# Every second one-hot of a DLRM tower compares with a row number from SBUF in place of one from PSUM

## The chip, the cores and the metric

One Trainium2 chip, one of its cores. The metric is the device time of one execution in microseconds (us): lower is better. The kernel before was run three times; its median is 387.64 us.

## What is computed

A recommendation tower over 2048 samples: 26 embedding rows of 128 numbers are looked up per sample, the 27 vectors (with the dense one) are multiplied with each other, and the 351 products go with the dense features through three layers.

```python
def reference(r_dense_features, ids, tbl_0, ..., tbl_25, W_top1, b_top1, W_top2, b_top2, W_top3):
    def _L0_rec_ref(dense_features, sparse_features):
        combined = jnp.concatenate([dense_features[:, None, :], sparse_features], axis=1)
        interactions = jnp.einsum('bfd,bgd->bfg', combined, combined)
        interactions_flat = interactions[:, _IU0, _IU1]          # the pairs i < j
        return jnp.concatenate([dense_features, interactions_flat], axis=1)
    e = jnp.stack([tbl_0[ids[:, 0]], ..., tbl_25[ids[:, 25]]], axis=1)
    z = _L0_rec_ref(r_dense_features, e)
    h = jnp.concatenate([z, r_dense_features], axis=1)
    h = jnp.maximum(h @ W_top1 + b_top1, 0.0)
    h = jnp.maximum(h @ W_top2 + b_top2, 0.0)
    return h @ W_top3
```

## The kernel before

The samples go in 16 tiles of 128, and two tiles make a chunk of 256 (`CHUNKS` = 8). There are two ways to an embedding row.

**Gathered tables** (`GATHERED`, 17 of the 26). GpSimd issues one indirect DMA per table and tile, 272 in all (L434), which brings 128 rows into `rows`. They come in five units per tile (4, 4, 3, 3 and 3 tables), and `rows` is a ring of five units: GpSimd issues unit n once TensorE has transposed unit n-5 (`unit_ready`). TensorE waits for the gathers of a unit to land (`gathered`), transposes them into `unit_ps` (L447), and ScalarE copies them to `emb` (L582). Units are numbered 0 to 79 here.

**Picked tables** (`PICKED`, 9 small ones in 5 turns; four turns have two tables, the last has one). Their tables sit in SBUF as `halves`, split into a high and a low part, and a row is picked by a matmul with a one-hot matrix (L481, into `turn_ps`). A table lies in 8 or 10 parts of 128 rows, and each part needs one one-hot for the 256 samples of the chunk. So a chunk has 44 picks (`PICK_ITEMS`; 34 of them with two tables and 10 with one), and as many one-hots. VectorE builds them in `build_one_hot`: it compares the ids of the chunk (`ids_sb`, int32 in SBUF) with the row number that each partition holds for this part. In chunk 0 this is a `tensor_scalar` with the operand `row_sb` in SBUF (L691). From chunk 1 on it is a `tensor_tensor` whose second input is the same column, copied once to PSUM (`row_ps` in `row_bank`, L755) and broadcast over the samples (L694). `one_hot` is a ring of four: VectorE builds one-hot i when pick i-4 is done (`one_hot_used`), and TensorE waits for each one-hot (`one_hot_ready`).

Every engine walks the same list, `schedule()`. Per tile it has the Gram products of the tile before (L464) and, for every second tile, 14 picks and the three layers of an earlier chunk (`mlp_item`, L532); for the tiles between, 30 picks: 4, then the Gram products, then 26 in one stretch, with the units spread between by columns of work. The 26 picks are 16 with two tables (4 matmuls each) and 10 with one (2 matmuls each). Seven tiles have that stretch (t = 2, 4, ... 14). VectorE also splits the pairs that come back from DRAM into a high and a low part (`split_pairs`, L717 and L719), and in the first chunk the tables (`split_table`, L700).

After the last unit (79) TensorE has only the Gram products of the last tile and the layers of the last two spans left, which take their inputs from there.

Of the kernel before, what the change touches and what calls it, by code (L numbers as in the profile page):

```python
# [174 lines left out]
def build(nc, gathered_ids, picked_ids, x_t, x_p, tables, w_pairs, w_dense_a, w_dense_b, b1, w2, b2, w3, eye, row_of, out):  # L175
# [7 lines left out]
    with ExitStack() as ctx:  # L183
# [494 lines left out]
        def _(dve):  # L678
            def build_one_hot(i):
                c, n = divmod(i, PICKS)  # L680
                turn, part = PICK_ITEMS[n]
                of_turn, parts = TURNS[turn]
                slot = (NT * c + turn) % ID_SLOTS
                if part == 0:
                    dve.wait_ge(ids_in[slot], 16 * ((NT * c + turn) // ID_SLOTS + 1))
                if i >= RING:
                    dve.wait_ge(one_hot_used, i + 1 - RING)
                size = len(of_turn) * CHUNK
                at = PART_KINDS.index(parts) * max(PART_KINDS) + part
                if c == 0:  # L690
                    nc.vector.tensor_scalar(one_hot[:, i % RING, 0:size], ids_sb[:, slot, 0:size],  # L691
                                            row_sb[:, at:at + 1], None, ALU.is_equal).then_inc(one_hot_ready, 1)
                else:
                    nc.vector.tensor_tensor(one_hot[:, i % RING, 0:size], ids_sb[:, slot, 0:size],  # L694
                                            row_ps[:, at:at + 1].broadcast_to([P, size]),
                                            ALU.is_equal).then_inc(one_hot_ready, 1)
# [60 lines left out]
            for event in events:  # L757
                for i in one_hots_at(event):
                    build_one_hot(i)
                if event[0] == "table":  # L760
                    split_table(event[1])
                elif event[0] == "weights":
                    split_weights()
                elif event[0] == "pairs":
                    split_pairs(*event[1:])
                elif event == ("unit", 0, 0):
                    for i in range(RING):
                        build_one_hot(i)
                elif event == ("mlp", LAST_Q - 1, (ACCS - 1, LAST_K[ACCS - 1])):
                    take_results(LAST_Q - 1)  # L770
                elif event[0] == "mlp" and event[1] == LAST_Q and event[2][1] == LAST_K[event[2][0]]:
                    take_mid(event[2][0])
                elif event == ("sums", PAIR_TILES - 1):
                    take_last_sum(1)
                    take_last_sum(3)
                elif event == ("mlp", LAST_Q + 1, (ACCS - 2, LAST_K[ACCS - 2])):
                    take_last_second()
# [68 lines left out]
```

## Time and profile before

| | us |
|---|---|
| three runs | 387.39, 387.64, 388.36 |
| the profiled execution, whole | 390.14 |
| its span, first to last instruction | 388.3 |
| PE busy (matmuls) | 352.4 (91%) |
| POOL busy (issuing gathers) | 264.8 (68%) |
| DVE busy | 226.3 (58%) |

The span is from the first to the last instruction that the profile shows; 1.8 us of the execution lie around it. PE is TensorE, DVE VectorE, ACT ScalarE, POOL GpSimd, SP SyncE. A busy share is an average, and it leaves out time in which an engine's own front end prepares its next instruction; "issue" in a wait names time in which the engine waited for nothing that the profile shows. The profiled execution took 2.5 us more than the median run.

### The profile page before, as it was taken

The numbers are of one execution on the slowest core, as the hardware profiler recorded it, in microseconds if no ns is written. First come the engines' busy times: TensorE is split into PE (matmuls) and PEld (weight loads), VectorE is DVE, ScalarE is ACT, GpSimd is POOL, SyncE is SP. The second block draws the span as 40 slices with busy tenths as digits, with TensorE's granted clock in tenths as the row PEclk, the third lists the DMA queues.
The fourth block names the chain that finished last, engine by engine and source line by source line (L and its number), as shares of the span: only waits on it lengthen the run. The fifth ranks groups of instructions, "written<-read, shape, count | busy, mean of one in ns | idle before, by whom it ended". The sixth has DMA issues, their size and how long they took to land.

```text
span 388.3 us, 9759 instructions
## 1 busy us (share of the span) xinstructions
PE 352.4 (91%) x4144; PEld 328.0 (84%) x4144; DVE 226.3 (58%) x432; ACT 137.5 (35%) x302; POOL 264.8 (68%) x276
## 2 busy tenths in 40 slices
PE   0568857999999999999999999999979999988987
PEld 0568757998989998999899998999879998977886
DVE  2697955594359735793559535963558535920221
ACT  3244222423342434343442435243432435243201
POOL 6788777777777777777777777777777777770000
PEclk9998996999999999999999999999998999999986
DMA  7899332865337462969266724755285832634300
GB/s 182 258 321 242 119 124 67 104 171 108 113 78 179 128 114 66 152 157 109 62 139 161 123 80 76 193 119 106 66 161 143 96 83 64 161 98 85 48 22 0
DMA packets 63365, 47.35 MB, mean 122 GB/s; under 512 B 41733, under 2 KB 57317, under 8 KB 63322
## 3 DMA queue, kind: packets, MB, share of 16 engines
q1 hardware_dynamic: 52360, 28.52, 37.0%
q0 software_dynamic: 8704, 17.84, 16.7%
q10 hardware_dynamic: 2258, 0.37, 0.6%
q8 instruction: 33, 0.54, 0.6%
q14 instruction: 10, 0.08, 0.1%
HBM read 39.33 MB, written 7.36 MB: 120 GB/s over the span
## 4 chain that ended last, share of the span: by engine, by line
PE 81%; SPq 5%; DMA 4%; issue 4%; DVE 3%; ACT 2%
PE turn_ps L481 36%; PE mlp_ps L532 22%; PE gram_ps L464 14%; PE unit_ps L447 8%; DMA stage<-tbl 2%; SPq L338 2%; SPq L295 1%; DVE one_hot L691 1%; DVE halves L700 1%; DMA raw_pairs<-gram_scratch 1%; DMA gram_scratch<-stage 1%; SPq L291 1%; ACT halves L653 1%; PE turn_ps L551 1%; PE unit_ps L551 0%
## 5 line engine op out<-in xcount | busy, mean ns | idle before, releaser
L434 POOL DMA_INDIRECT rows<-tbl,index x272 | 264.6, 973 | 84.9 <-issue 81.1
L694 DVE TENSOR_TENSOR one_hot<-ids_sb,row_bank 128x512 fp32r<-128x512 int32 (+1 forms) x308 | 171.5, 622 | 102.3 <-PE turn_ps L481 101.7
L481 PE MATMUL turn_ps<-one_hot,halves 128*128 128x256 f32 x1248 | 182.9, 300 | 15.5 <-issue 8.9
L481 PEld LDWEIGHTS turn_ps<-one_hot,halves 128*128 128x128 f32 x1248 | 165.5, 196 | 21.1 <-issue 9.7
L582 ACT COPY emb<-unit_ps 128x384 f32<-128x384 f32 (+1 forms) x80 | 45.8, 573 | 52.2 <-PE unit_ps L447 50.2
L464 PE MATMUL gram_ps<-emb 128*54 128x54 f32 x2048 | 58.5, 214 | 2.3 <-ACT emb L582 0.9
L464 PEld LDWEIGHTS gram_ps<-emb 128*54 128x54 f32 x2048 | 54.2, 130 | 7.5 <-issue 3.3
L447 PE MATMUL unit_ps<-eye_sb,rows 128*128 128x128 f32 x272 | 45.1, 282 | 12.5 <-DMA rows<-tbl,index 12.5
L615 ACT COPY emb<-turn_ps 128x256 f32<-128x256 f32 (+1 forms) x80 | 25.9, 383 | 63.4 <-PE turn_ps L481 63.4
L532 PE MATMUL mlp_ps<-pairs,wp 117*128 117x256 f32 (+1 forms) x288 | 47.2, 303 | 0.9 <-DVE pairs L719 0.9
L447 PEld LDWEIGHTS unit_ps<-eye_sb,rows 128*128 128x128 f32 x272 | 31.9, 143 | 16.9 <-issue 15.1
L600 ACT COPY stage<-gram_ps 118x432 f32<-118x432 f32 x64 | 33.1, 520 | 36.1 <-PE gram_ps L464 32.1
L532 PE MATMUL mlp_ps<-hidden,w_sb 128*128 128x256 f32 (+3 forms) x180 | 40.8, 371 | 2.0 <-DVE hidden L723 1.0
L532 PEld LDWEIGHTS mlp_ps<-pairs,wp 117*128 117x128 f32 x288 | 39.0, 190 | 3.2 <-DVE pairs L719 1.5
L532 PEld LDWEIGHTS mlp_ps<-hidden,w_sb 128*128 128x128 f32 (+1 forms) x180 | 27.9, 181 | 8.0 <-issue 0.8
L640 ACT ACTIVATE hidden<-mlp_ps,b_sb 128x256 f32<-128x256 f32 x28 | 13.3, 476 | 36.7 <-PE mlp_ps L532 36.7
L691 DVE TENSOR_SCALAR one_hot<-ids_sb,row_sb 128x512 fp32r<-128x512 int32 (+1 forms) x44 | 18.4, 469 | 3.7 <-PE turn_ps L481 3.5
L532 PE MATMUL mlp_ps<-x_mlp,wx_sb 128*128 128x256 f32 (+1 forms) x64 | 18.6, 371 | 0.0
L700 DVE TENSOR_TENSOR halves<-stage,halves 128x1024 fp32r<-128x1024 f32 (+1 forms) x7 | 8.9, 1277 | 7.5 <-ACT halves L653 7.5
L717 DVE CAST pairs<-raw_pairs 117x256 fp32r<-117x256 f32 (+1 forms) x27 | 7.6, 280 | 9.0 <-DMA raw_pairs<-gram_scratch 8.5
L644 ACT ACTIVATE hidden<-mlp_ps,b_sb 128x256 f32<-128x256 f32 x14 | 6.6, 474 | 15.8 <-PE mlp_ps L532 15.8
L719 DVE TENSOR_TENSOR pairs<-raw_pairs,pairs 117x256 fp32r<-117x256 f32 (+1 forms) x27 | 10.7, 397 | 0.9
(37 smaller groups left out, 59.4 us busy)
## 6 DMA issues: line engine op xcount, KB each, us to landing
ids_sb<-picked_ids SPq DMA_DIRECT2D x32, 256.0 KB, 8.2
gram_scratch<-stage SPq DMA_DIRECT2D x28, 182.2 KB
rows<-tbl,index POOLq DMA_INDIRECT x272
stage<-tbl SPq DMA_DIRECT2D x6, 512.0 KB, 8.7
raw_pairs<-gram_scratch SPq DMA_DIRECT2D x21, 117.0 KB
emb<-tbl SPq DMA_DIRECT2D x2, 640.0 KB, 10.6
gram_scratch<-stage SPq DMA_DIRECT2D x28, 42.2 KB
x_tile<-x_t SPq DMA_DIRECT2D x16, 64.0 KB
```

What stands on the lines that cost most here:

```text
L434: nc.gpsimd.indirect_dma_start(out=rows[:, n % ROW_SLOTS, a, :], out_offset=None, in_=tables[f], in_offset=bass.IndirectOffsetOnAxis(ap=in ...
L447: last = nc.tensor.transpose(unit_ps[:, a * TILE:(a + 1) * TILE], rows[:, n % ROW_SLOTS, a, :], eye_sb[:, :])
L464: last = nc.tensor.matmul(gram_ps[n % 2][h * STRIP:h * STRIP + STRIP_COLS, a * STRIP_COLS:(a + 1) * STRIP_COLS], some, some, start=True, s ...
L481: last = nc.tensor.matmul(turn_ps[(NT * c + turn) % 2][:, a * CHUNK:(a + 1) * CHUNK], halves[:, half, at:at + DIM], one_hot[:, (PICKS * c ...
L532: last = nc.tensor.matmul(o, lhs, rhs, start=(k == 0 and i == 0), stop=(k == LAST_K[acc] and i == len(pieces) - 1))
L582: nc.scalar.copy(emb_place(t, PLACE[UNITS[u][0]], size), unit_ps[:, 0:size * TILE].rearrange("d (f q s) -> d f q s", f=size, s=IN_STRIP)). ...
L600: nc.scalar.copy(to[0:USED_ROWS, :, :, q0:q0 + BATCH_GROUPS], gram_ps[n % 2][0:USED_ROWS, 0:BATCH_GROUPS * STRIP_COLS].rearrange("r (q g m ...
L615: last = nc.scalar.copy(emb_place(CHUNK_TILES * c + j, place, size), src[:, :, j])
L640: nc.scalar.activation(h1[:, acc, 0:n], src[:, 0:n], ACT.Relu, bias=b1_sb[:, acc:acc + 1]).then_inc(mlp_taken, 1)
L691: nc.vector.tensor_scalar(one_hot[:, i % RING, 0:size], ids_sb[:, slot, 0:size], row_sb[:, at:at + 1], None, ALU.is_equal).then_inc(one_ho ...
L694: nc.vector.tensor_tensor(one_hot[:, i % RING, 0:size], ids_sb[:, slot, 0:size], row_ps[:, at:at + 1].broadcast_to([P, size]), ALU.is_equa ...
L700: nc.vector.tensor_tensor(table_half(1, n), raw_tables[n], table_half(0, n).bitcast(F32), ALU.subtract).then_inc(low_split, 1)
```

## The change

In `build_one_hot`, one-hots of odd parts use the `tensor_scalar` with `row_sb` in all chunks, where before only those of chunk 0 did. The order of all instructions stays as it is, on every engine.

```diff
@@ build_one_hot
                 size = len(of_turn) * CHUNK
                 at = PART_KINDS.index(parts) * max(PART_KINDS) + part
-                if c == 0:
+                if c == 0 or part % 2:
                     nc.vector.tensor_scalar(one_hot[:, i % RING, 0:size], ids_sb[:, slot, 0:size],
                                             row_sb[:, at:at + 1], None, ALU.is_equal).then_inc(one_hot_ready, 1)
                 else:
```

All turns have an even number of parts, so the two forms alternate without a break. On VectorE, before, from the last one-hots of chunk 0 on:

```order
L691 TENSOR_SCALAR one_hot<-ids_sb,row_sb 128x512 x2
L691 TENSOR_SCALAR one_hot<-ids_sb,row_sb 128x256 x10
L694 TENSOR_TENSOR one_hot<-ids_sb,row_bank 128x512 x4
L705 TENSOR_TENSOR wx_sb<-wx_sb,emb 128x512
L707 CAST wp<-hidden 117x1536
L709 TENSOR_TENSOR wp<-hidden,wp 117x1536
L694 TENSOR_TENSOR one_hot<-ids_sb,row_bank 128x512 x30
L694 TENSOR_TENSOR one_hot<-ids_sb,row_bank 128x256 x10
```

The same place on VectorE after the change:

```order
L691 TENSOR_SCALAR one_hot<-ids_sb,row_sb 128x512 x2
L691 TENSOR_SCALAR one_hot<-ids_sb,row_sb 128x256 x10
L694 TENSOR_TENSOR one_hot<-ids_sb,row_bank 128x512
L691 TENSOR_SCALAR one_hot<-ids_sb,row_sb 128x512
L694 TENSOR_TENSOR one_hot<-ids_sb,row_bank 128x512
L691 TENSOR_SCALAR one_hot<-ids_sb,row_sb 128x512
L705 TENSOR_TENSOR wx_sb<-wx_sb,emb 128x512
L707 CAST wp<-hidden 117x1536
L709 TENSOR_TENSOR wp<-hidden,wp 117x1536
L694 TENSOR_TENSOR one_hot<-ids_sb,row_bank 128x512
L691 TENSOR_SCALAR one_hot<-ids_sb,row_sb 128x512
L694 TENSOR_TENSOR one_hot<-ids_sb,row_bank 128x512
```

Nothing moved: of 44 one-hots of a chunk 22 changed their form (17 of two tables, 512 columns; 5 of one table, 256 columns), which is 154 in chunks 1 to 7: 119 of 512 columns and 35 of 256.

## Rows read from the trace of the kernel before

**Rows 1.** The page, part 1: busy us (share of span) xinstructions.
```profile
PE 352.4 (91%) x4144; PEld 328.0 (84%) x4144; DVE 226.3 (58%) x432; ACT 137.5 (35%) x302; POOL 264.8 (68%) x276
```

**Rows 2.** Waits, whole span: engine tile line, waited for: us, times, longest.
```profile
DVE one_hot L694 <- PE turn_ps L481: 101.7, 54, 6.3
POOL rows L434 <- issue: 81.1, 266, 0.3
PE unit_ps L447 <- DMA rows<-tbl,index: 12.5, 1, 12.5
PE turn_ps L481 <- issue: 8.9, 2, 6.4
```

**Rows 3.** Groups by line and form: xcount | busy us, mean ns | idle before.
```profile
L434 POOL DMA_INDIRECT rows<-tbl,index x272 | 264.6, 973 | 84.9 <-issue 81.1 <-DMA index<-gathered_ids 2.3 <-PE unit_ps L447 1.5
L694 DVE TENSOR_TENSOR one_hot<-ids_sb,row_bank 128x512 fp32r<-128x512 int32 x238 | 148.0, 682 | 101.4 <-PE turn_ps L481 101.1 <-issue 0.2
L694 DVE TENSOR_TENSOR one_hot<-ids_sb,row_bank 128x256 fp32r<-128x256 int32 x70 | 24.5, 416 | 0.9 <-PE turn_ps L481 0.6
L691 DVE TENSOR_SCALAR one_hot<-ids_sb,row_sb 128x512 fp32r<-128x512 int32 x34 | 15.2, 494 | 3.5 <-PE turn_ps L481 3.5
L691 DVE TENSOR_SCALAR one_hot<-ids_sb,row_sb 128x256 fp32r<-128x256 int32 x10 | 3.2, 382 | 0.1
```

**Rows 4.** Chain that ended last, one stretch of 26 picks: start us, us, what.
```profile
199.71 3.35 PE turn_ps L481 x28
203.06 0.33 PE unit_ps L447 x3
203.39 3.71 PE turn_ps L481 x28
207.09 0.33 PE unit_ps L447 x3
207.42 3.48 PE turn_ps L481 x24
210.90 0.33 PE unit_ps L447 x3
211.23 1.10 PE turn_ps L481 x8
```

**Rows 5.** Timeline of VectorE in the same stretch: start us, us, instructions merged.
```profile
200.23 13.70 DVE L694 TENSOR_TENSOR one_hot<-ids_sb,row_bank 128x512 fp32r<-128x512 int32 x27 [0.23 <-PE turn_ps L481]
```

**Rows 6.** Timeline at the end: last gather, last unit, last instruction.
```profile
349.03 0.94 POOL L434 DMA_INDIRECT rows<-tbl,index  x1 [0.30 <-issue]
...
357.95 0.49 PE L447 MATMUL unit_ps<-eye_sb,rows 128*128 128x128 f32 x3
...
386.58 0.26 ACT L629 COPY emb<-mlp_ps 1x128 f32<-1x128 f32 x1 [2.60 <-PE mlp_ps L532]
```

**Rows 7.** DMA queue of the gathers in 352.0:352.6 us: packets, MB, share.
```profile
q0 software_dynamic: 1, 0.00, 0.3%
```

**Rows 8.** POOL issuing gathers, by stretch: us, busy (xcount), PEclk, DMA share, GB/s.
```profile
2.70:43.80 41.10, 32.51 (x28) 0.96 0.88 252
85.00:343.00 258.00, 195.23 (x207) 0.99 0.56 117
```

**Rows 9.** Timeline, first chunk: gathers, and the SBUF compares beside them.
```profile
33.60 0.97 POOL L434 DMA_INDIRECT rows<-tbl,index  x1 [0.30 <-issue]
34.88 1.28 POOL L434 DMA_INDIRECT rows<-tbl,index  x1 [0.30 <-issue]
...
33.53 3.30 DVE L691 TENSOR_SCALAR one_hot<-ids_sb,row_sb 128x512 fp32r<-128x512 int32 x8
```

**Rows 10.** POOL around the six gathers stretched beside SBUF compares alone; columns as in Rows 8.
```profile
sum 8.00, POOL 7.33; mean POOL 1.22
```

## The prediction

> **What bounds the kernel now.** I read the shares first: TensorE is busy 91% of the span, GpSimd 68%, VectorE 58% [rows 1]. That names TensorE, but a share of 68% can hide a full engine, so the waits come next. GpSimd's idle time is 266 pieces of "issue" of at most 0.3 us, with 81.1 us in total, against 1.5 us of waiting for TensorE [rows 2, 3]. A gather of 0.94 us and 0.30 us of issue make 1.25 us, and 207 of them fill 258 us without a break [rows 6, 8]. So **GpSimd is full** from its first gather to its last at 349.97 us; its ring never holds it back. TensorE waits for a landed gather only once, at the very start (12.5 us) [rows 2]. There are two chains of nearly the same length, and TensorE's is the later one. How much later is read at the end: the last gather is issued at 349.03 + 0.94 = 349.97, its last packet starts moving between 352.0 and 352.6 (one packet of that queue is left in this window) [rows 7], say 352.4; TensorE transposes its unit at 357.95 [rows 6]. **The slack of the gathers is 357.95 - 352.4 = 5.6 us.** From 357.95 to the end of the span at 388.3 nothing depends on GpSimd any more.
>
> **What the change takes away.** VectorE mostly waits for TensorE (101.7 us [rows 2]), but not in the stretches of 26 picks. There it runs 27 compares in 13.70 us back to back [rows 5]. TensorE shows "busy" and no wait, yet its pace gives it away: 28 matmuls took 3.35 us, then 3.71, then 24 took 3.48 and 8 took 1.10 [rows 4]. At the first pace (0.1196 us each) these would be 3.35, 2.87 and 0.96, so it loses 0.36 + 0.61 + 0.14 = 1.1 us there, once the ring of four one-hots is used up. A compare with PSUM takes 148.0/238 = 0.62 us of VectorE (512 columns) or 24.5/70 = 0.35 (256); one with SBUF 15.2/34 = 0.45 or 3.2/10 = 0.32 [rows 3]. The 27 compares of a stretch (17 of 512 columns and 10 of 256) become 9 x 0.62 + 8 x 0.45 + 5 x 0.35 + 5 x 0.32 = 12.5 us, where TensorE needs 88 x 0.1196 + 3 x 0.33 = 11.5 and starts with the 1.1 us lead that 13.7 against 12.6 shows now. That suffices: the 1.1 us go, in seven stretches, **7.8 us off TensorE's chain**. Outside the stretches VectorE waits anyway, and the shorter compares bring nothing.
>
> **What of it can arrive.** TensorE can come forward only until the gathers stop it, and that is 5.6 us before the last unit. Even with GpSimd untouched the profiled execution would end at 390.14 - 5.6 = 384.6 us, and not at 382.3.
>
> **What the change adds.** The compare with SBUF slows the gathers. In the first chunk, where all compares have this form, 28 gathers fill 41.10 us, later 207 fill 258 [rows 8]: 1.47 us against 1.25, an excess of 6.1 us. Part of it belongs to the splits of the tables (L700), which read two tensors from SBUF and are not touched. Six gathers of that stretch took 7.33 us with only SBUF compares beside their start, so 7.33 - 6 x 0.943 = 1.67 us over their normal time (195.23/207 = 0.943) [rows 8, 10]; one of them is 34.88, with 1.28 us [rows 9]. The gather at 33.60 had a compare beside all of it and took 0.97 [rows 9]. I read this so: a compare holds the gather up only if it was running when the gather starts, for the rest of the compare, at most 0.34 us. With some 0.03 us for each of five others, 44 compares cost 1.8 us, nearly all of it by the 34 long ones: 0.05 us each. Cross-check from lengths: a compare of 0.49 us [rows 3] meets the start of a gather, one in 1.25 us, in some 3 of 10 cases, and costs 0.17 us on average then: 0.05. So chunks 1 to 7 give 119 x 0.05 = 6.0 us, and the 35 short ones, which did 0.03 us in ten, 0.1 to 0.6. **GpSimd's chain becomes 6.3 us longer.** Bounds: below, nothing, if the compares never meet a start (they are paced by TensorE and not by GpSimd); above, the whole excess of the first chunk laid on its 44 compares, 6.1/44 x 154 = 21 us. I take the value from the six gathers, since only compares stand beside them, and from half to one and a half times that is well possible.
>
> The Trainium skill, "SBUF — State Buffer", section "Who interferes with whom", speaks against this change: a VectorE instruction in a mode that uses both its ports and a GpSimd instruction exclude each other for the whole instruction, and tensor_scalar can enter that mode while tensor_tensor cannot. That there is such an exclusion, the trace agrees: 1.28 us beside 0.94 [rows 9]. That it holds for the whole instruction, it does not: a compare would then wait out a gather of 0.94 us, and its mean is 0.49, and the gather at 33.60 would not have finished in 0.97 beneath a row of compares.
>
> **The sum.** TensorE's chain: 390.14 - 7.8 = 382.3. GpSimd's: 384.6 + 6.3 = 390.9. The later one decides: **390.9 us**, with the last gather issued at 356.3, landed at 358.7, and the end 30 us behind its transposes as now. Against the profiled execution that is 0.8 us more, against the median of 387.64 it is 3.3 us more (0.8%). The two differ by 2.5 us, and the profiled one has a pause of TensorE in the middle of its picks (8.9 us in two pieces of "issue" [rows 2]) that lies on TensorE's chain and not on GpSimd's. If the timed runs lack part of such pauses, TensorE's chain is shorter in them, and GpSimd's, which now sets the end, is not. So I do not take the 2.5 us off. If instead everything is slower under the profile, the median would be 388.4.
>
> A measurement of this kernel tells about 0.3% (1.2 us) from no change: faster is under 386.5, slower over 388.8.
>
> **Rivals.**
> The first is that the compares do not hold up the gathers, since they start at other times. For it: the pieces of the picks are paced by TensorE, and most of the 34 long compares passed without harm in the first chunk. Against it: the gathers run free of TensorE, so over 154 compares all positions should come up. It gives 384.6 us, the slack of 5.6 us taken up, and with up to 1.9 us of delay it stays faster than 386.5. This is the case on the other side, and its point of decision is 1.9 us of delay. Chance 0.18.
> The second is a delay between, 1.9 to 4.2 us, or a profile that slows both chains alike: 386.5 to 388.8, no change. Chance 0.22.
> The third is that the price is that of the whole first chunk, 0.14 us for each compare: 384.6 + 21 = 406 us. For it: a gather takes its delays from whatever reads beside it. Against it: the largest delays there stand beside L700. Chance 0.05, within the slower ones.
> The fourth is that the waits for gathers cost clock. The engine's clock was granted in full over nearly all of the later stretch [rows 8]. If the waits before the last units bring it down, the last part runs longer by one or two us: 392 to 393. It lies in the slower ones too, 0.10.
> The last is that the port is held once for the gather itself, so that compares lose as much as gathers, VectorE gets no faster, and TensorE keeps its chain. The end is then 390 to 391 again, as GpSimd's chain sets it. 0.05.
>
> **Numbers.** The forecast's own case (delay of 4.2 to 10 us, 388.8 to 394.6) has 0.40. Slower together: 0.40 + 0.05 + 0.10 + 0.05 = 0.60; same 0.22; faster 0.18. The range from 385.5 to 394.6 leaves out the 406 and the part of the first rival with hardly any delay, together under 0.2.
>
> **What would show it.** Right: the gathers' busy time rises from 264.6 to some 271 us with the number of gathers as it is, the last one starts near 355.3 instead of 349.03; TensorE waits for DMA in front of L447 in many units, first where the gathers land late; VectorE's busy time falls by 119 x 0.17 + 35 x 0.03, some 21 us; the stretch of picks has its 28 matmuls at 3.35 us each time. Wrong: gathers that keep 0.944 us and 349.03 (first rival), or waits for gathers that stay absent while the time rises (then VectorE or the clock is the cause). The prediction also falls if 0.30 us of issue between gathers changes, which I have held fixed.

## The result and the profile after

| | before | after |
|---|---|---|
| median of 20 runs | 388.14 | 393.77 |
| lowest and highest | 385.02 to 392.48 | 387.19 to 401.36 |
| the profiled execution, whole | 390.14 | 394.32 |
| its span | 388.3 | 392.5 |

All times are in us. The changed kernel is slower: the ratio is 1.0083, with a 95% interval of 1.0048 to 1.0119. The forecast was 390.9, 0.84% over the median of before. Ratios here are of undisturbed runs alone (of the changed kernel 9 of the 20, up to 392.54) against the kernel before measured beside them, medians are over all runs of a kernel, and so the two do not always move alike: the medians above differ by 1.45%.

The page of the changed kernel, part 1 (busy us, share of the span, instructions):

```profile
PE 350.0 (89%) x4144; PEld 326.4 (83%) x4144; DVE 205.7 (52%) x432; ACT 138.1 (35%) x302; POOL 274.2 (70%) x276
```

Against [rows 1] VectorE works 20.6 us less and GpSimd 9.4 us more. Its waits over the whole span (engine, tile, line, waited for: us, times, longest):

```profile
POOL rows L434 <- issue: 79.2, 260, 0.3
...
PE unit_ps L447 <- DMA rows<-tbl,index: 17.5, 5, 11.5
```

Its groups by line and form (xcount | busy us, mean ns | idle before):

```profile
L434 POOL DMA_INDIRECT rows<-tbl,index x272 | 273.9, 1007 | 85.0 <-issue 79.2 <-PE unit_ps L447 3.4 <-DMA index<-gathered_ids 2.4
...
L694 DVE TENSOR_TENSOR one_hot<-ids_sb,row_bank 128x512 fp32r<-128x512 int32 x119 | 81.1, 681 | 90.2 <-PE turn_ps L481 90.0
L691 DVE TENSOR_SCALAR one_hot<-ids_sb,row_sb 128x512 fp32r<-128x512 int32 x153 | 75.2, 502 | 33.8 <-PE turn_ps L481 33.4
```

The gathers took 264.6 us of GpSimd [rows 3] and take 273.9, with the same idle time between them (84.9 before, 85.0 now). The 3.4 us that the line puts down to TensorE are 11 pieces of 0.30 us, each as long as a piece of issue, so the ring holds nothing back: GpSimd was full and still is. Its windows (us, busy, granted clock, DMA share, GB/s) show where the time is added:

```profile
2.70:43.80 41.10, 32.65 (x28) 0.92 0.96 253
85.00:343.00 258.00, 196.87 (x201) 0.99 0.55 114
```

For the gathers, the first chunk, which the change leaves alone, is as it was; TensorE's granted clock there was 0.92 and not 0.96 [rows 8], which comes up again below. Behind it 201 gathers fit into the 258 us where 207 did [rows 8], 0.979 us each in place of 0.943.

TensorE now waits for gathers five times. The first, 11.5 us, is the old one at the start; the other four make 6.0 us. Timeline of TensorE, the first and the last of the four (the others are at 185.74, with 0.85 us, and at 207.23, with 1.58):

```profile
163.17 0.55 PE L447 MATMUL unit_ps<-eye_sb,rows 128*128 128x128 f32 x3 [1.56 <-DMA rows<-tbl,index]
...
250.54 0.55 PE L447 MATMUL unit_ps<-eye_sb,rows 128*128 128x128 f32 x3 [2.01 <-DMA rows<-tbl,index]
```

And the chain that ended last, two stretches of picks (start us, us, what), the first from its second group of 28 matmuls on. In the first no gather is late, in the second one is:

```profile
120.59 3.35 PE turn_ps L481 x28
...
124.26 3.49 PE turn_ps L481 x24
...
128.08 1.03 PE turn_ps L481 x8
...
197.61 9.58 DMA rows<-tbl,index
...
207.23 0.55 PE unit_ps L447 x3
207.78 3.37 PE turn_ps L481 x28
```

The second group of 28 went from 3.71 to 3.35, as forecast; the 24 stayed at 3.49. In the second stretch the chain leaves TensorE and goes through a gather whose rows landed 9.58 us after its issue. Its timeline at the end, GpSimd's last gather and unit 79:

```profile
358.40 0.94 POOL L434 DMA_INDIRECT rows<-tbl,index  x1 [0.30 <-issue]
...
362.12 0.49 PE L447 MATMUL unit_ps<-eye_sb,rows 128*128 128x128 f32 x3
```

The last gather is issued 9.4 us later than in [rows 6] and unit 79 is 4.2 us later, which is the whole difference of the spans. The distance between the two fell from 8.0 to 2.8 us.

Not all of the 4.2 us can come from the change. Unit 4 is transposed before the first changed compare runs (at 46.12). Timeline, before and after:

```profile
41.60 0.49 PE L447 MATMUL unit_ps<-eye_sb,rows 128*128 128x128 f32 x3
```

```profile
43.03 0.49 PE L447 MATMUL unit_ps<-eye_sb,rows 128*128 128x128 f32 x3
```

So 1.4 us were there already, in the window where the granted clock was 0.92, and 2.7 us came behind it.

### The profile page after: what moved, and what is told of

It reads as the page before. It is cut to its first block, busy times and chain, and to the rows that moved or that the text cites. A ratio compares the mean times of both kernels' runs of the same rounds, so it can differ in the third digit from the quotient of the medians.

```text
span 392.5 us, 9759 instructions
## 1 busy us (share of the span) xinstructions
PE 350.0 (89%) x4144; PEld 326.4 (83%) x4144; DVE 205.7 (52%) x432; ACT 138.1 (35%) x302; POOL 274.2 (70%) x276
## 4 chain that ended last, share of the span: by engine, by line
PE 58%; DMA 12%; POOL 11%; SPq 7%; issue 7%; DVE 3%; ACT 2%
PE turn_ps L481 23%; PE mlp_ps L532 18%; POOL rows L434 11%; PE gram_ps L464 9%; PE unit_ps L447 6%; DMA rows<-tbl,index 5%; DMA emb<-tbl 3%; DMA raw_pairs<-gram_scratch 2%; DMA gram_scratch<-stage 2%; SPq L295 2%; SPq L291 2%; SPq L338 2%; DVE one_hot L691 1%; PE turn_ps L551 1%; SPq L332 1%
## 5 line engine op out<-in xcount | busy, mean ns | idle before, releaser
L434 POOL DMA_INDIRECT rows<-tbl,index x272 | 273.9, 1007 | 85.0 <-issue 79.2
L481 PE MATMUL turn_ps<-one_hot,halves 128*128 128x256 f32 x1248 | 179.5, 298 | 17.2 <-issue 8.8
L481 PEld LDWEIGHTS turn_ps<-one_hot,halves 128*128 128x128 f32 x1248 | 163.6, 197 | 21.1 <-issue 9.6
L694 DVE TENSOR_TENSOR one_hot<-ids_sb,row_bank 128x512 fp32r<-128x512 int32 (+1 forms) x154 | 95.5, 620 | 91.0 <-PE turn_ps L481 90.0
L691 DVE TENSOR_SCALAR one_hot<-ids_sb,row_sb 128x512 fp32r<-128x512 int32 (+1 forms) x198 | 91.1, 471 | 36.6 <-PE turn_ps L481 36.0
L532 PE MATMUL mlp_ps<-pairs,wp 117*128 117x256 f32 (+1 forms) x288 | 47.7, 304 | 1.5 <-DVE pairs L719 1.4
L532 PEld LDWEIGHTS mlp_ps<-pairs,wp 117*128 117x128 f32 x288 | 39.2, 191 | 4.1 <-DVE pairs L719 2.5
L532 PE MATMUL mlp_ps<-hidden,w_sb 128*128 128x256 f32 (+3 forms) x180 | 40.7, 371 | 2.0 <-DVE hidden L723 1.0
L532 PEld LDWEIGHTS mlp_ps<-hidden,w_sb 128*128 128x128 f32 (+1 forms) x180 | 27.9, 181 | 7.9 <-issue 0.8
L532 PE MATMUL mlp_ps<-x_mlp,wx_sb 128*128 128x256 f32 (+1 forms) x64 | 18.6, 371 | 0.0
L719 DVE TENSOR_TENSOR pairs<-raw_pairs,pairs 117x256 fp32r<-117x256 f32 (+1 forms) x27 | 10.7, 395 | 0.9
```

Source lines behind the costliest of these rows:

```text
L434: nc.gpsimd.indirect_dma_start(out=rows[:, n % ROW_SLOTS, a, :], out_offset=None, in_=tables[f], in_offset=bass.IndirectOffsetOnAxis(ap=in ...
L481: last = nc.tensor.matmul(turn_ps[(NT * c + turn) % 2][:, a * CHUNK:(a + 1) * CHUNK], halves[:, half, at:at + DIM], one_hot[:, (PICKS * c ...
L532: last = nc.tensor.matmul(o, lhs, rhs, start=(k == 0 and i == 0), stop=(k == LAST_K[acc] and i == len(pieces) - 1))
L719: nc.vector.tensor_tensor(pairs[:, 1, k, col:col + n], whole, high.bitcast(F32), ALU.subtract).then_inc(pairs_split, 1)
```

## The experiments

The theory: the compares with SBUF hold up a full GpSimd, and its gathers then hold TensorE; without that TensorE would gain. Below, "unit 79" is the start of its transposes in the profiled execution, "last gather" the end of its issue. "Units 4 to 79" is the time between the starts of these two units' transposes, which leaves out what differs before the first changed compare (ring7 changes that part too). The gathers' busy time of the relieved kernels is left out, since they have fewer gathers.

| kernel | ratio to before (95%) | median | gathers busy | last gather | unit 79 | units 4 to 79 | span |
|---|---|---|---|---|---|---|---|
| before | 1 | 388.14 | 264.6 | 349.97 | 357.95 | 316.3 | 388.3 |
| changed | 1.0083 (1.0048 to 1.0119) | 393.77 | 273.9 | 359.34 | 362.12 | 319.1 | 392.5 |
| changed, again | 1.0106 (1.0022 to 1.0191) | 393.51 | 273.1 | 358.52 | 363.13 | 321.4 | 392.5 |
| relief_before | 1.0029 (0.9977 to 1.0080) | 388.37 | - | 347.46 | 360.67 | 316.8 | 386.8 |
| relief_after | 0.9961 (0.9894 to 1.0028) | 386.90 | - | 344.01 | 357.11 | 313.7 | 386.2 |
| all_sbuf | 1.0284 (1.0155 to 1.0413) | 398.65 | 277.2 | 362.68 | 367.04 | 325.2 | 397.4 |
| odd_two_sbuf | 1.0266 (1.0180 to 1.0352) | 395.36 | 274.1 | 359.53 | 362.85 | 320.6 | 389.0 |
| odd_scalar_psum | 1.0102 (1.0043 to 1.0161) | 389.94 | 270.2 | 355.66 | 360.67 | 318.9 | 386.8 |
| small_ids_before | 0.9970 (0.9902 to 1.0039) | 384.88 | 264.1 | 349.35 | 353.88 | 310.4 | 383.3 |
| small_ids_after | 1.0208 (1.0120 to 1.0295) | 391.96 | 274.6 | 360.05 | 362.28 | 319.4 | 388.4 |
| ring7 | 1.0051 (0.9986 to 1.0116) | 388.71 | 273.3 | 358.65 | 363.68 | - | 393.1 |
| ring7_late | 1.0003 (0.9954 to 1.0052) | 387.00 | 265.1 | 350.43 | 356.05 | 314.1 | 386.1 |
| relief_ring7_late | 0.9901 (0.9845 to 0.9958) | 383.56 | - | 340.12 | 352.88 | 310.7 | 382.0 |

One warning for the reader of this table: from unit 79 to the end of the span, where the work is the same in all, it is 30.4 us before and after the change, 26.1 in relief_before, odd_scalar_psum and small_ids_after, 26.2 in odd_two_sbuf and 29.1 to 30.4 in the others. Windows of that part, before and relief_before (us, busy of PE, PEld, DVE, ACT, POOL, granted clock, DMA share, GB/s):

```profile
357.95:388.30 30.35, 24.89 (x264) 22.23 (x262) 6.41 (x23) 4.48 (x11) 0.00 (x0) 0.83 0.14 25
```

```profile
360.67:386.80 26.13, 20.63 (x264) 18.21 (x262) 6.41 (x23) 4.48 (x11) 0.00 (x0) 1.00 0.17 29
```

The four profiles with 26.1 or 26.2 us were granted 1.00 there, the others 0.81 to 0.88, and the whole difference is TensorE's busy time. It goes with no edit: before and after the change both had 0.83. So spans of single profiles differ by up to 4 us by the clock of their end, and between two profiles the column of units 4 to 79 is the one to compare.

**1 and 2: GpSimd relieved.** From tile 1 on, units gather 3, 3, 3, 3 and 2 tables and not 4, 4, 3, 3 and 3; TensorE still transposes all of `rows`, the left out ones with the values of an earlier tile, and it waits only for the gathers that are left. That leaves out 45 of the 272 gathers and nothing else, in both kernels. The first kernel is the one before with it, the second the changed one.

```diff
+FRESH = [3, 3, 3, 3, 2]
...
-                    for a, f in enumerate(unit):
+                    for a, f in enumerate(unit[:FRESH[u]] if t else unit):
```

> The kernel before with 45 of the 272 gathers left out: from the second tile on, 3, 3, 3, 3 and 2 tables are fetched per unit instead of 4, 4, 3, 3 and 3, and the old rows are used in their place, so the output is not the reference's; TensorE's work is the same. Theory (two chains, TensorE's is the later one before the change): GpSimd's chain gets some 56 us shorter, the time stays at that of the kernel before within 0.5%, and GpSimd starts to wait for TensorE. Rival (the gathers already cost TensorE time that no wait shows): some us faster.

> The changed kernel with the same 45 gathers left out. Theory (the change shortens TensorE's chain by 7.8 us and lengthens only GpSimd's, which now has room): about 7.8 us, 2%, faster than the kernel before, with the 28 matmuls of the stretches at 3.35 us and no wait for gathers; the gathers are still stretched. Rival (the change slows something other than the gathers, or VectorE never held TensorE up): no faster than relief_before, or as slow as the changed kernel.

Waits of relief_before, then of relief_after: GpSimd now waits for TensorE, where its issue was nearly all it waited for [rows 2].

```profile
POOL rows L435 <- PE unit_ps L448: 68.1, 44, 4.2
```

```profile
POOL rows L435 <- PE unit_ps L448: 56.8, 42, 3.5
```

The chain of relief_before in one stretch from its second group of 28 on, and that of relief_after in the same:

```profile
164.26 3.70 PE turn_ps L482 x28
...
168.28 3.47 PE turn_ps L482 x24
...
172.08 1.10 PE turn_ps L482 x8
```

```profile
162.27 3.35 PE turn_ps L482 x28
...
165.95 3.23 PE turn_ps L482 x24
...
169.50 1.03 PE turn_ps L482 x8
```

The relief moves the kernel before by nothing that can be measured (316.8 us from unit 4 to 79, where it was 316.3), so its gathers bound nothing. It takes the changed kernel from 393.77 to 386.90. The interval of relief_after ends at 1.0028, under the 1.0048 at which that of the changed kernel begins. **The 0.8% are the gathers' doing**, and without them the change is no loss: 0.9961/1.0029 = 0.993, with intervals that overlap. In the traces unit 79 comes 3.6 us sooner than in relief_before, of which 3.1 lie behind unit 4 and 2.6 from the first stretch on. The gain is there but small: 0.35 + 0.24 + 0.07 = 0.66 us in this stretch and not 1.1, and nothing near the 7.8 us that were expected.

**3: all compares with SBUF.** `if c == 0:` of the kernel before becomes `if True:`, 308 compares changed in place of 154.

> Every one-hot of every chunk compares with the operand in SBUF: 308 of them in chunks 1 to 7 where the change has 154. Theory (each such compare costs GpSimd 0.06 us, 9.3 us over 154, and GpSimd's chain sets the end): gathers busy 264.6 + 308 x 0.06 = 283 us, the time some 9 us over that of the changed kernel. Rival (the price saturates, since a gather can be held up only once): busy 276 to 279 us and 2 to 4 us over the changed kernel. Rival (gathers are not the cause): as fast as the changed kernel or faster, since VectorE is faster.

Groups of all_sbuf by form, and its wait for gathers:

```profile
L434 POOL DMA_INDIRECT rows<-tbl,index x272 | 277.2, 1019 | 85.1 <-issue 79.6 <-PE unit_ps L447 3.0 <-DMA index<-gathered_ids 2.4
...
L691 DVE TENSOR_SCALAR one_hot<-ids_sb,row_sb 128x512 fp32r<-128x512 int32 x272 | 129.9, 511 | 136.4 <-PE turn_ps L481 133.8 <-issue 1.5
```

```profile
PE unit_ps L447 <- DMA rows<-tbl,index: 23.1, 6, 11.4
```

Twice as many compares add 12.6 us to the gathers and not 18.6, so the price is not a fixed sum per compare; the busy time is that of the first rival. The median still rises by 4.9 us over the changed kernel, between the 9 us of the theory and the 2 to 4 of that rival: TensorE waits 11.7 us for gathers beside the first wait, where it was 6.0.

**4 and 5: which part of the new form does it.** Odd parts with a `tensor_tensor` whose second input is the same column in SBUF (both inputs from SBUF, and not the fast form, as `tensor_scalar` is called here for its shorter time); and odd parts with a `tensor_scalar` whose operand is the column in PSUM (fast form, one input from SBUF).

```diff
+                elif part % 2:
+                    nc.vector.tensor_tensor(one_hot[:, i % RING, 0:size], ids_sb[:, slot, 0:size],
+                                            row_sb[:, at:at + 1].broadcast_to([P, size]),
+                                            ALU.is_equal).then_inc(one_hot_ready, 1)
```

```diff
-                if c == 0:
+                if c and part % 2:
+                    nc.vector.tensor_scalar(one_hot[:, i % RING, 0:size], ids_sb[:, slot, 0:size],
+                                            row_ps[:, at:at + 1], None, ALU.is_equal).then_inc(one_hot_ready, 1)
+                elif c == 0:
```

> As the change, but the odd one-hots use tensor_tensor with the row number broadcast from SBUF: the compare is as long as that with PSUM, 0.68 us, and reads two tensors from SBUF. Theory (what holds a gather up at its start is a second stream that VectorE reads from SBUF, whatever the instruction, as L700 did in the first chunk): gathers are held up for the rest of a 0.68 us compare, 0.58 x 0.58 / 2 / 1.25 = 0.13 us each, 154 x 0.12 = 18 us more, time above 400 us. Rival (only the faster mode of tensor_scalar does it): gathers busy 265 us and the time of the kernel before.

> As the change, but the tensor_scalar of the odd one-hots takes its row number from PSUM; only the ids come from SBUF. It tells whether the operand in SBUF or the fast form of the compare holds up the gathers. Theory (the fast form streams the ids themselves through the second port): compares of 0.50 us and gathers busy some 274 us as with the change, the same time as the change. Rival (the operand in SBUF is the second stream): gathers busy 265 us with compares as fast, and the time of the kernel before or some 3 us less.

Groups by form of odd_two_sbuf, then of odd_scalar_psum:

```profile
L434 POOL DMA_INDIRECT rows<-tbl,index x272 | 274.1, 1008 | 85.0 <-issue 80.8 <-DMA index<-gathered_ids 2.4 <-PE unit_ps L447 1.8
...
L694 DVE TENSOR_TENSOR one_hot<-ids_sb,row_sb 128x512 fp32r<-128x512 int32 x119 | 81.9, 688 | 28.2 <-PE turn_ps L481 28.2
```

```profile
L434 POOL DMA_INDIRECT rows<-tbl,index x272 | 270.2, 993 | 85.0 <-issue 80.5 <-DMA index<-gathered_ids 2.4 <-PE unit_ps L447 2.1
...
L691 DVE TENSOR_SCALAR one_hot<-ids_sb,row_bank 128x512 fp32r<-128x512 int32 x119 | 67.3, 565 | 31.2 <-PE turn_ps L481 31.2
```

Both hold the gathers up, and neither in the measure that was expected. Two inputs from SBUF add 9.5 us and not 18, about as much as the change, while the compare stays at 0.69 us: all of the loss and nothing of the gain. By its ratio of 1.0266 it is the slower of the two kernels; units 4 to 79, with 320.6 against 319.1 us, and the medians tell them apart by only 1.5 and 1.6 us.

The fast form with its operand in PSUM adds 5.6 us. By the rows of the traces 1.3 of them lie in the first chunk, where nothing is changed, and some 2.8 in gathers that met a changed compare, where these made 7.5 in the changed kernel. Its mean of 0.565 us is a mixture. Of the 119 compares of 512 columns 61 took 0.48 or 0.49 us, as the compare with SBUF does undisturbed; 23 took 0.73 or 0.74, and they started 0.45 to 0.46 us into a gather. Timeline, one such gather and its compare:

```profile
160.84 0.94 POOL L434 DMA_INDIRECT rows<-tbl,index  x1 [0.30 <-issue]
161.30 0.73 DVE L691 TENSOR_SCALAR one_hot<-ids_sb,row_bank 128x512 fp32r<-128x512 int32 x1
```

In the changed kernel the compares at that place took 0.47 us and the gather 1.05 to 1.06: the same two meet, and the other one waits. That only the kernel before leaves the gathers nearly alone (one input from SBUF, no fast form) is what these two show.

**6 and 7: the loads of ids.** In the trace of the change the late gathers land while the loads of `ids_sb` run (two are issued at 196.37, the gather that lands 9.58 us later at 197.61). From the twelfth on, these loads go to 16 of the 128 partitions; the one-hots of the others are then built from old ids, and the rest of the kernel is whole.

```diff
-                sp.dma_start(ids_sb[:, n % ID_SLOTS, 0:(n1 - n0) * CHUNK].rearrange("p (a m) -> p a m", m=CHUNK),
-                             picked_ids_c[c][n0:n1].unsqueeze(0).broadcast_to([P, n1 - n0, CHUNK])
+                p = P if n < 11 else 16
+                sp.dma_start(ids_sb[0:p, n % ID_SLOTS, 0:(n1 - n0) * CHUNK].rearrange("p (a m) -> p a m", m=CHUNK),
+                             picked_ids_c[c][n0:n1].unsqueeze(0).broadcast_to([p, n1 - n0, CHUNK])
```

> The kernel before with the loads of ids cut to 16 of 128 partitions from chunk 2 on (the rest keeps old ids, so the output is not the reference's); they go on the same DMA engines as the gathers and each moves 256 KB. Theory (before, no gather that lands late costs anything): the time of the kernel before within 0.5%.

> The changed kernel with the same cut in the loads of ids. Theory (TensorE's three pauses of 1.7 to 2.2 us are gathers that are stretched and land 5 to 7 us late behind the loads of ids): the pauses go, the gathers stay at 274 us busy, and the time falls by some 4 to 6 us below that of the changed kernel, near the kernel before. Rival (the last gather alone sets the end, as predicted): as slow as the changed kernel within 1 us.

Of small_ids_after the wait for gathers, and the end in its timeline:

```profile
PE unit_ps L448 <- DMA rows<-tbl,index: 20.6, 11, 11.3
```

```profile
359.11 0.94 POOL L435 DMA_INDIRECT rows<-tbl,index  x1 [0.30 <-issue]
...
362.28 0.49 PE L448 MATMUL unit_ps<-eye_sb,rows 128*128 128x128 f32 x3
```

For the kernel before, the ratio of 0.9970 is within the 0.5% of the theory. For the changed one my expectation fell. The landings did get shorter: on the chain of small_ids_after they take 3.14 to 4.75 us. But the pauses did not go: there are ten of them, 9.3 us in all, and unit 79 comes at 362.28, where it came at 362.12. With small loads the kernel before has its unit 79 already at 353.88, with the last gather at 349.35; the change moves the gathers 10.7 us and unit 79 8.4 us, all but the 2.3 us by which their distance could shrink (4.5 to 2.2). So the late landings beside loads decide where TensorE waits, and **the pace of GpSimd decides how much**. That is the chain of the prediction's sum, seen here without the cover of the loads; it costs 7.1 us by the medians and 9.0 between units 4 and 79. It is no clean cut on the gathers, though: TensorE itself got faster with small loads (310.4 us between these units, not 316.3), in part since a pause of "issue" near 290 us, 2.49 us before the change and 2.32 after, is missing in both. Why that pause goes is not shown.

**8 to 10: a longer ring in place of a faster compare.** If TensorE loses time in the stretches only since the four one-hots run out, seven buffers give it back with the old compare. ring7 sets `RING = 7` in the kernel before.

> The kernel before with seven one-hots in the ring in place of four, all compares as before. TensorE's loss in the seven stretches (0.36 + 0.61 + 0.14 us) should go, since VectorE enters them three compares (1.8 us) further ahead, and the gathers keep 0.94 us. Theory (the change fails only by the gathers): some 5 us faster than the kernel before, 1.2%, held there by the gathers, with pauses of TensorE where they land late. Rival (TensorE's loss is something else than the ring): the time of the kernel before, and 3.71 and 3.48 us in the stretches as now.

Its chain in the first stretch, and the timeline of GpSimd and VectorE in the first chunk:

```profile
123.11 3.35 PE turn_ps L481 x28
...
126.78 3.35 PE turn_ps L481 x28
...
130.45 2.87 PE turn_ps L481 x24
...
133.65 0.95 PE turn_ps L481 x8
```

```profile
29.70 6.59 POOL L434 DMA_INDIRECT rows<-tbl,index  x1 [0.30 <-issue]
...
29.97 2.36 DVE L700 TENSOR_TENSOR halves<-stage,halves 128x1024 fp32r<-128x1024 f32 x2
32.24 3.92 DVE L691 TENSOR_SCALAR one_hot<-ids_sb,row_sb 128x512 fp32r<-128x512 int32 x10
```

The stretch does run at 3.35, 3.35, 2.87 and 0.95, the numbers that the prediction worked out for a TensorE that never lacks a one-hot. But the gathers became 8.7 us longer although no compare of the later chunks changed, and all of it lies in the first chunk: with more buffers VectorE ran its work there without a break, and one gather stood still for 6.59 us beside it. The ratio of 1.0051 is no gain. So ring7_late lets the first chunk run four ahead and only the rest seven, and relief_ring7_late adds the relief of experiments 1 and 2 (the same gathers are left out).

```diff
-RING = 4
+RING = 7
+FIRST = 4
...
-                if i >= RING:
-                    dve.wait_ge(one_hot_used, i + 1 - RING)
+                lead = FIRST if i < PICKS + FIRST else RING
+                if i >= lead:
+                    dve.wait_ge(one_hot_used, i + 1 - lead)
```

> The kernel before with seven one-hots in the ring from chunk 1 on, and a lead of four as before in chunk 0, so that VectorE does not run without a pause beside the first gathers; all compares as before. Theory (the first chunk cost the deeper ring its gain): no gather over 2.5 us, gathers busy 265 us, the 24 and 8 matmuls of the stretches in 2.88 and 1.0 us, TensorE's chain 7 us shorter, the end held by the gathers some 5 us (1.2%) below the kernel before. Rival (as ring7): no gain, with TensorE waiting for gathers.

> The same ring with the 45 gathers left out as in relief_before (the output is not the reference's). It measures the whole loss of TensorE in the stretches, of which relief_after got back 3 us. Theory: 7 us (1.8%) below the kernel before, and 4 us below relief_after. Rival (the ring is not the loss): as relief_after or slower.

The waits for pairs in ring7_late (PE before L532 had 0.9 us of them in the kernel before):

```profile
DVE pairs L723 <- DMA raw_pairs<-gram_scratch: 9.4, 5, 4.2
...
PE mlp_ps L537 <- DVE pairs L725: 2.6, 4, 1.0
```

The gathers are back at 265.1 us and most stretches are some 1 us shorter, yet unit 79 comes only 1.9 us sooner and the ratio is 1.0003, where 1.2% were expected: part of the gain turns into waits for pairs that return from DRAM, 1.7 us more than before, and one late gather costs 1.0. With the gathers relieved too, unit 79 is at 352.88, 7.8 us before relief_before (6.1 of it behind unit 4), and the ratio is 0.9901. So even the whole 1.1 us per stretch is worth about 4 us of time against the kernel before, where 7 were expected, and only on a GpSimd with room. No kernel here that computes everything is measurably faster than the one before.

**11: the changed kernel again.**

> The changed kernel once more, on the chip and beside the runs of this job. Theory: 0.5 to 1.2% slower than the kernel before, gathers busy 272 to 276 us.

It repeats: 1.0106, the gathers busy for 273.1 us, with last gather and unit 79 within about 1 us of the first profile, and this time three late waits, 7.0 us in all, beside the one at the start.

## Why the prediction was right, and where its steps missed

**GpSimd is full: right.** 84.9 and 85.0 us of idle time before the gathers in the two kernels, in pieces of 0.30, and every added us of busy time moved the last gather by one: +9.3 and +9.4. The 0.30 us that I held fixed stayed.

**What a compare costs the gathers: right in kind, short in size.** The price of a compare was to be 0.05 us (0.041 over all 154), and with all of the 9.3 us laid on the 154 it was 0.060. Counted over the rows of the two traces, 45 gathers began under a compare of 512 columns and lost 5.5 us, where the forecast had 6.0; the picture was right for these. Timeline of the changed kernel, gathers and compares in one stretch:

```profile
158.78 0.49 DVE L691 TENSOR_SCALAR one_hot<-ids_sb,row_sb 128x512 fp32r<-128x512 int32 x1 [0.23 <-PE turn_ps L481]
158.89 1.20 POOL L434 DMA_INDIRECT rows<-tbl,index  x1 [0.30 <-issue]
...
160.39 0.94 POOL L434 DMA_INDIRECT rows<-tbl,index  x1 [0.31 <-issue]
160.88 0.70 DVE L691 TENSOR_SCALAR one_hot<-ids_sb,row_sb 128x512 fp32r<-128x512 int32 x1
...
161.64 1.06 POOL L434 DMA_INDIRECT rows<-tbl,index  x1 [0.30 <-issue]
162.10 0.47 DVE L691 TENSOR_SCALAR one_hot<-ids_sb,row_sb 128x512 fp32r<-128x512 int32 x1
```

The gather at 158.89 began under a compare and took 0.26 us more, the one at 160.39 began free and took 0.94. What I had not counted is the third: it began free too and took 1.06, with a compare that started 0.46 us into it. 59 gathers had a compare start within them and lost 1.95 us in all, 0.11 us each for those met at this place and nothing for most others. So the compares made some 7.5 us. The other 1.8 of the 9.3 come from gathers that began under other instructions of VectorE (L705, L709, L719) more often than before, which no term of the forecast held.

The compare at 160.88 took 0.70 us, 0.2 more than its mean: VectorE is held as well. It ended at 161.58, 0.25 us after its gather (161.33). So did every compare of 512 columns that was stretched by a gather already running, within 0.02 us, 25 in the changed kernel and 47 in odd_scalar_psum; those that started in the first 0.43 us of a gather took 0.47 to 0.49 and were not held at all. I read this so: a compare meets the gather only with its last 0.25 us, and these wait for the gather's end. My last rival, that compares lose as much as gathers, is refuted by the mean of 0.502.

On this point the Trainium skill, "SBUF — State Buffer", section "Who interferes with whom", says that a VectorE instruction with two inputs from SBUF contends with a GpSimd instruction that reads SBUF. The run agrees: odd_two_sbuf added 9.5 us to the gathers, without the fast form. The same section lets whoever issued first keep the shared ports for its whole instruction. The trace agrees for the second half of a gather, at whose end the stretched compares go on; for its first 0.43 us, in which compares run unhindered, it does not, and there the measurement decides.

**TensorE gains 7.8 us: wrong, the term that was mis-sized.** It gained some 3 us in relief_after (3.1 against relief_before between units 4 and 79), where no gather held it. The step that failed is "12.5 us of VectorE suffice for TensorE's 11.5 with the 1.1 us lead": it compares sums over the whole stretch. TensorE's need is uneven: at 0.1196 us a matmul, 0.24 us for a pick of one table against 0.48 for two. Timeline of VectorE in the changed kernel, among the ten short compares:

```profile
212.25 0.41 DVE L694 TENSOR_TENSOR one_hot<-ids_sb,row_bank 128x256 fp32r<-128x256 int32 x1
212.58 0.35 DVE L691 TENSOR_SCALAR one_hot<-ids_sb,row_sb 128x256 fp32r<-128x256 int32 x1
212.84 0.41 DVE L694 TENSOR_TENSOR one_hot<-ids_sb,row_bank 128x256 fp32r<-128x256 int32 x1
```

Two of them start 0.59 us apart, 0.30 us each against the 0.24 that TensorE needs, so the matmuls of the short picks still go at VectorE's pace, and in the stretch shown first the 24 stayed at 3.49 [rows 4]. The loss of the 28 went, 0.36 us per stretch, and of the rest little. That the full 1.1 us were there to be had, ring7 shows with 2.87 for the 24. The miss did not touch the sum, which took GpSimd's chain; it touches the floor of 384.6 and the rival with 0.18. relief_after, with a median 1.2 us under that of the kernel before and 3.1 us less than relief_before between units 4 and 79, shows how little even compares that cost the gathers nothing would have brought.

**What can arrive, the slack of 5.6 us: right at its place, too simple as a picture.** I took the gathers for late only at the end. The waits came in the middle, at 163 to 251 us, where a gather needed 8.70 to 9.58 us from the start of its issue to its landing, against some 3.4 at the end (349.03 to 352.4). I foretold waits in many units; there were four beside the first, and none at unit 79 itself. Their 6.0 us, less TensorE's 3.1, leave 2.9, and unit 79 moved by 2.7 behind unit 4; the 1.4 us before it are not the change's. small_ids_after shows that the total comes out the same if the landings are not delayed, since GpSimd's pace then sets it: 362.28.

**The sum.** Unit 79 was to come at 358.7 and came at 362.12, 3.4 us later: 3.0 of them are the mis-sized delay of the gathers (issued at 359.34, not 356.3), 0.4 the distance behind them. By the ratio the loss is 3.2 us of 388.14, as the 3.3 of the forecast; by the medians it is 5.6. So the direction, the cause and the order of size were right, and the exact agreement of 0.83% with 0.84% is partly luck.

**The signs.** VectorE's busy time fell by 20.6 us (21 foretold). The last gather starts at 358.40 (355.3 foretold), the gathers' busy time is 273.9 (271). The clock was granted as before, 0.99 in the later stretch and 0.83 from unit 79 on in both kernels, so the fourth rival is out. The third, 0.14 us per compare, is out too.

## What to carry to other kernels

An engine that shows 70% busy can be full: add the time between its instructions, and ask of any change elsewhere what it does to that one. A faster instruction that holds up a full engine is paid for there, and an operand in PSUM with the slower form can be the better choice; the whole cost of either shows only when the full engine is relieved in both kernels. When a producer is slower than its consumer by little, compare them item by item through the ring, not by sums over the stretch. And before a difference between two profiles is laid on an edit, take off what was there before the edit acts (1.4 us here) and what the clock makes of the end (up to 4 us here).

## What the runs showed of the hardware

An indirect DMA of 0.94 us stood for 6.59 us while VectorE ran two splits with both inputs in SBUF and then compares with SBUF without a pause (ring7); in the kernel before, the worst beside compares alone was 1.28, and the gather at 33.60 took 0.97 beneath eight compares in a row [rows 9]. What decides between the two is not shown, but the cost of one compare can't be carried from one place to another, and all_sbuf shows that it isn't a sum over them either (12.6 us for 308, 9.3 for 154). Moving only the scalar operand to PSUM does not free GpSimd: the gathers that met such a compare still lost some 2.8 us, and VectorE waited more in exchange. A gather and a compare that meet decide by a few hundredths of a us which of the two waits. And the rows of a gather landed up to 9.58 us after the start of its issue in the middle of the kernel.
